# Seven 128-token tiles in the second feed-forward layer, a fourth batch attending over the plain context, and bias columns placed between value chunks

### Which function is being tuned?

```python
# x: (8, 112, 256)   ctx_1024: (8, 375, 256)   everything float32
x = x + L0_xattn(layernorm(x), ctx, ctx, ...)     # 16 heads
x = x + L0_ffn(layernorm(x), ...)                 # top-1 mixture, 8 experts of 112 slots
x = x + L1_xattn(layernorm(x), ctx, ctx, mask, ...)
    # q = x@Wq + bq; k = ctx@Wk + bk; v = ctx@Wv + bv; one head
    # probs = softmax(q k^T / 4 + mask term); context = probs @ v
x = x + L1_ffn(layernorm(x), W1, b1, W2, b2, scale)
    # lt = x[:, 1:17]; even, odd = lt[:, ::2], lt[:, 1::2]
    # m1 = even[:, :4, :, None] * odd[:, :4, None, :]  -> (B, 1024, 256)
    # m2 = even[:, 4:, :, None] * odd[:, 4:, None, :]  -> (B, 256, 1024)
    # h = gelu(x W1^T + scale * x m1^T + b1)
    # out = h W2^T + scale * h m2^T + b2
```

### What does the change do?

The values before the experts are 4 chunks instead of 5, and the 20 one-column products (16 and 4) that make the bias columns stand between them. `RAW` gains batch 2, so 12 chunks are made instead of 15. Behind the experts 2 chunks stand instead of 3, and in the pipeline one in step 2 instead of one each in steps 0 and 1. The product with the plain context goes to bank 2 or 3 instead of bank 5. DVE combines batches 1, 2, 3 in steps 0, 1, 2 and batches 4, 5 in step 3. The second layer runs over 7 tiles of 128 tokens, one behind the first pair and two behind each other; the residual rows are copied to that layout by transfers, and each tile is stored by one transfer.

```diff
+def tiles_behind(p):
+    return (0,) if p == 0 else (2 * p - 1, 2 * p)
-CTX_BEFORE_BIAS, CTX_BEFORE_EXPERTS = 2, 3
-CTX_IN_SECOND = {0: 1, 1: 1}
+CTX_IN_SECOND = {2: 1}
-RAW = (3, 4, 5)
+RAW = (2, 3, 4, 5)
 def combined_in(i):
-    return {0: (1, 2), 4: (6, 7)}.get(i, (i + 2,) if i < 4 else ())
+    return {0: (1,), 1: (2,), 2: (3,), 3: (4, 5), 4: (6, 7)}.get(i, ())
...
 def bias_columns():
-                pe.wait_ge(bq_ready, 1)
                 n = next_bank(spare)
                 o = open_bank("WQKB", n)
+                project_context(1, [k for k in spare if k != n])
                 for side in range(2):
                     for m in range(DT):
                         for k in range(DT):
                             pe.matmul(o[:, DT * side + m:DT * side + m + 1], w_at1[...], bcol[...])
+                    project_context(1, [k for k in spare if k != n])
+                pe.wait_ge(bq_ready, 1)
                 for k in range(DT):
                     mm = pe.matmul(o[0:S, 2 * DT:2 * DT + 1], bq_wide[:, k, :], bcol[:, 3, k:k + 1])
                 mm.then_inc(filled[n], 1)
+                project_context(1, spare)
...
 elif stage == 4 and b in RAW:
-                    o = open_bank(("PC", b), 5)
+                    o = open_bank(("PC", b), 3 - s)
...
-            def second_layer(b):
-                p, x = divmod(b, 2)
-                n = 4 + x
+            def second_layer(t):
+                n = 4 if t == 0 else 5 - t % 2
                 for ft in range(FT):
-                    pe.matmul(o[0:S, 0:D], gT[p % 2][:, ft, x * S:(x + 1) * S], w2f[:, ft, :], ...)
+                    pe.matmul(o[:, 0:D], gT[:, ft, t * P:(t + 1) * P], w2f[:, ft, :], ...)
-            def second_low_rank(b):
-                pe.matmul(bank(n)[0:S, 0:D], vT[p % 2][:, x * S:(x + 1) * S], evenq[:, b, :], ...)
+            def second_low_rank(t):
+                pe.matmul(bank(n)[:, 0:D], vT[:, t * P:(t + 1) * P], evenq[:, t, :], ...)
...
 def place_v(p):                                   # ACT
-                act.activation(vT[p % 2][:, :], o[:, 0:2 * S], ACT.Copy).then_inc(free, 1)
+                for x in range(2):
+                    ins = act.activation(vT[:, ...], o[:, x * S:(x + 1) * S], ACT.Copy, scale=half_rows[:, x:x + 1])
...
 def combine(b):                                   # DVE
+    # the part from gathered rows, add_rows(b), comes one batch earlier for b < BY_PRODUCT
...
-            def finish_ffn(b):
+            def finish_ffn(t):
+                for b in (t, t + 1):
+                    v.wait_ge(ld_rest[b], 16 * len(tile_pieces(b)))
+                v.tensor_tensor(rest[:, t, :], o[:, 0:D], rest[:, t, :], ALU.add).then_inc(free, 1)
...
+            def residual_to_tiles(b):             # SP
+                sp.wait_ge(xb2_ready, b + 1)
+                for lo, hi, t, row in tile_pieces(b):
+                    sp.dma_start(rest[row:row + hi - lo, t, :], xres[lo:hi, b, :]).then_inc(ld_rest[b], 16)
+            def store(t):
+                sp.wait_ge(*drained_at(("F2", t)))
+                sp.dma_start(out.rearrange("b s d -> (b s) d")[t * P:(t + 1) * P], rest[:, t, :])
```

More of the change, by code:

```diff
@@ L91 @@
 FFN_STEPS = FFN_AT + 8
+NTILES = T // P
 QS = 4
@@ L99, in first_of, with tile_pieces @@
     return {0: 0, 1: 1, 3: 2, 5: 3}.get(j)
+def tile_pieces(b):
+    first = b * S
+    cut = min(S, (first // P + 1) * P - first)
+    pieces = [(0, cut, first // P, first % P)]
+    if cut < S:
+        pieces.append((cut, S, first // P + 1, 0))
+    return pieces
+def tiles_behind(p):
+    return (0,) if p == 0 else (2 * p - 1, 2 * p)
 def second_of(i):
@@ L249, in build @@
         hid = [cut(heads, FT * S).rearrange("p (f s) -> p f s", f=FT) for _ in range(2)]
-        evenq = cut(heads, NB * D).rearrange("p (b o) -> p b o", b=NB)
+        rest = heads[:, at[0] - 2 * FT * S:at[0]].rearrange("p (t o) -> p t o", t=NTILES)
+        vT = heads[:, 0:T]
+        evenq = cut(heads, NTILES * D).rearrange("p (t o) -> p t o", t=NTILES)
         odd2 = cut(heads, 2 * DT * 32).rearrange("p (n k j) -> p n k j", n=2, k=DT)
@@ L315, in build @@
         sm1 = cut(late, 4 * NB).rearrange("p (b j) -> p b j", j=4)
-        gT = [cut(late, FT * 2 * S).rearrange("p (f s) -> p f s", f=FT) for _ in range(2)]
-        vT = [cut(late, 2 * S) for _ in range(2)]
+        gT = cut(late, FT * T).rearrange("p (f s) -> p f s", f=FT)
         evp = [cut(late, D) for _ in range(2)]
@@ L322, in build @@
         ubc = [cut(late, 4 * 2 * S).rearrange("p (j s) -> p j s", j=4) for _ in range(2)]
-        outs = [cut(late, D) for _ in range(2)]
+        half_rows = sb("half_rows", [P, 2])
         scale_t = sb("scale_t", [P, 1])
@@ L397, in build @@
         gelu_ready = sem("gelu_ready")
-        stored = [sem(f"out_stored{n}") for n in range(2)]
+        half_rows_ready = sem("half_rows_ready")
+        ld_rest = [sem(f"residual_by_tiles{b}") for b in range(NB)]
+        stored = sem("out_stored")
         dve = sem("dve_step")
@@ L733, in _ @@
                 if e == 0:
-                    project_context(CTX_BEFORE_BIAS, spare)
                     bias_columns()
-                    project_context(CTX_BEFORE_EXPERTS, spare)
                     expert_rows(0)
@@ L802, in attend @@
                                            pT1[s][0:KC, c, :], start=c == 0, stop=c == NKC - 1)
-                    mm.then_inc(filled[5], 1)
+                    mm.then_inc(filled[3 - s], 1)
                 elif stage == 4:
@@ L859, in by_odd_of_hidden @@
                     for q in range(QS):
-                        mm = pe.matmul(o[32 * q:32 * q + 32, 0:2 * S], odd2[:, s, k, :], gT[s][:, DT * q + k, :],
+                        mm = pe.matmul(o[32 * q:32 * q + 32, 0:2 * S], odd2[:, s, k, :], gT[:, DT * q + k, 2 * p * S:2 * (p + 1) * S],
                                        start=k == 0, stop=k == DT - 1, skip_group_check=True)
                 mm.then_inc(filled[n], 1)
-            def second_layer(b):
-                p, x = divmod(b, 2)
-                n = 4 + x
-                o = open_bank(("F2", b), n)
+            def second_layer(t):
+                n = 4 if t == 0 else 5 - t % 2
+                o = open_bank(("F2", t), n)
                 for ft in range(FT):
-                    pe.matmul(o[0:S, 0:D], gT[p % 2][:, ft, x * S:(x + 1) * S], w2f[:, ft, :],
-                              start=ft == 0, stop=False)
-            def second_low_rank(b):
[L873 to L877, removed]
+                    pe.matmul(o[:, 0:D], gT[:, ft, t * P:(t + 1) * P], w2f[:, ft, :], start=ft == 0, stop=False)
+            def second_low_rank(t):
+                read(("LV", (t + 1) // 2))
+                for b in (t, t + 1):
+                    pe.wait_ge(ld_even[b], 64)
+                n = place["F2", t][0]
+                pe.matmul(bank(n)[:, 0:D], vT[:, t * P:(t + 1) * P], evenq[:, t, :],
                           start=False, stop=True).then_inc(filled[n], 1)
@@ L897, in _ @@
                     if p < NPAIR - 1:
[L898 to L901, removed]
-                    else:
[L903 to L906, removed]
+                        for t in tiles_behind(p):
+                            second_layer(t)
+                        for t in tiles_behind(p):
+                            second_low_rank(t)
+                    else:
+                        for t in tiles_behind(p):
+                            second_layer(t)
+                            second_low_rank(t)
                 if i - 4 == NB - 1:
@@ L1056, in _ @@
                 if e == 0:
-                    copy_context_values(CTX_BEFORE_BIAS)
+                    copy_context_values(3)
                     o, free = full("WQKB")
@@ L1060, in _ @@
                     act.activation(bqbk[0:S, :], o[0:S, 2 * DT:2 * DT + 1], ACT.Copy).then_inc(free, 1)
-                    copy_context_values(CTX_BEFORE_EXPERTS)
+                    copy_context_values(1)
                     copy_xT("XE", 0)
@@ L1130, in gelu @@
                         act.wait_ge(pre_ready, 4 * p + ft // 2 + 1)
-                    act.activation(gT[p % 2][:, ft, :], gT[p % 2][:, ft, :], ACT.Gelu, bias=fb1col[:, ft:ft + 1])\
+                    pair = gT[:, ft, 2 * p * S:2 * (p + 1) * S]
+                    act.activation(pair, pair, ACT.Gelu, bias=fb1col[:, ft:ft + 1])\
                        .then_inc(gelu_ready, 1)
             def place_v(p):
+                if p == 0:
+                    act.wait_ge(half_rows_ready, 1)
                 o, free = full(("LV", p))
-                if p >= 2:
-                    act.wait_ge(*filled_at(("F2", 2 * p - 3)))
-                act.activation(vT[p % 2][:, :], o[:, 0:2 * S], ACT.Copy).then_inc(free, 1)
+                for x in range(2):
+                    ins = act.activation(vT[:, (2 * p + x) * S:(2 * p + x + 1) * S], o[:, x * S:(x + 1) * S], ACT.Copy,
+                                         scale=half_rows[:, x:x + 1])
+                ins.then_inc(free, 1)
```

(47 more changed lines are left out.)

### What did one profiled run look like?

One profiled execution on the slowest core, in us unless ns is written; L12 is line 12 of the kernel. 1 busy time (PEld: TensorE's weight loads), 2 busy tenths in 40 slices (PEclk: granted clock), 3 DMA queues, 4 the chain that ended last, 5 costly groups with the idle time before them and its releaser, 6 DMA issues.

```text
span 352.0 us, 8302 instructions
## 1 busy us (share of the span) xinstructions
PE 338.1 (96%) x3259; PEld 267.1 (76%) x3259; DVE 197.5 (56%) x633; ACT 143.6 (41%) x337; POOL 58.3 (17%) x96
## 2 busy tenths in 40 slices
PE   7989999999999999998989999998999999999996
PEld 6556767777777676775879988986778789797875
DVE  4576778867767686856711121217995577351500
ACT  2435545555464545462332221113446665332400
POOL 3200304010101010102200000155853121200000
PEclk9999999999999999999899999999999999999999
DMA  8966161720001000072191999822100110101000
GB/s 217 335 203 235 13 230 15 283 91 3 15 2 45 2 16 2 16 244 71 46 304 43 323 336 337 225 47 60 52 1 3 55 56 2 55 27 54 26 26 26
DMA packets 25015, 36.45 MB, mean 104 GB/s; under 512 B 2613, under 2 KB 21413, under 8 KB 24741
## 3 DMA queue, kind: packets, MB, share of 16 engines
q1 hardware_dynamic: 22290, 32.88, 29.4%
q0 software_dynamic: 768, 1.84, 1.8%
q10 hardware_dynamic: 1920, 1.21, 1.3%
HBM read 32.21 MB, written 3.72 MB: 102 GB/s over the span
## 4 chain that ended last, share of the span: by engine, by line
PE 83%; DVE 9%; DMA 3%; issue 2%; ACT 1%; POOL 0%; ACTq 0%; DVEq 0%; POOLq 0%
PE ps L718 8%; PE ps L869 8%; PE ps L728 8%; PE ps L522 7%; PE ps L847 7%; PE ps L472 6%; PE ps L564 6%; PE ps L543 5%; PE ps L444 4%; PE ps L586 3%; DMA w_in<-in_L_xattn_Wq 2%; PE ps L643 2%; PE ps L538 2%; PE ps L464 2%; PE ps L785 1%
## 5 line engine op out<-in xcount | busy, mean ns | idle before, releaser
L1472 POOL TENSOR_TENSOR rstd<-veps,neghalf 112x1 f32<-112x1 f32 x32 | 19.1, 596 | 151.8 <-DVE veps L1182 151.7
L989 ACT ACTIVATE heads<-ps 125x896 f32<-125x896 f32 x34 | 29.3, 915 | 13.8 <-PE ps L543 13.8
L718 PEld LDWEIGHTS ps<-xT,ring 128*128 128x128 f32 x256 | 29.8, 192 | 2.0 <-ACT xT L942 1.6
L718 PE MATMUL ps<-xT,ring 128*128 128x112 f32 x256 | 30.1, 275 | 1.1 <-ACT xT L942 1.1
L1226 DVE TENSOR_REDUCE mneg<-ps 112x2 f32<-112x750 f32 x32 | 29.7, 927 | 0.0
L728 PE MATMUL ps<-ring,heads 128*112 128x256 f32 x128 | 28.9, 379 | 0.0
L869 PE MATMUL ps<-heads,ring 128*112 128x256 f32 x128 | 28.8, 382 | 0.0
L522 PE MATMUL ps<-heads 32*112 32x375 f32 (+2 forms) x384 | 27.0, 391 | 0.1
L869 PEld LDWEIGHTS ps<-heads,ring 128*112 128x112 f32 x128 | 22.3, 177 | 6.1 <-issue 1.4
L472 PE MATMUL ps<-w_in,ctxT 128*125 128x256 f32 x96 | 25.8, 393 | 0.1
L543 PE MATMUL ps<-heads 32*125 32x224 f32 x384 | 25.6, 354 | 0.0
(11 more groups left out here) (174 smaller groups left out, 590.6 us busy)
## 6 DMA issues: line engine op xcount, KB each, us to landing
ring<-in_L_ffn_W SPq DMA_DIRECT2D x16, 1024.0 KB, 6.9
ctxT<-in_ctxT SPq DMA_DIRECT2D x8, 375.0 KB, 12.1
heads<-in_L_ffn_W SPq DMA_DIRECT2D x2, 1024.0 KB, 9.0
ring<-x_by_odd_rows_dram SPq DMA_DIRECT2D x4, 448.0 KB, 3.7
ring<-in_mask SPq DMA_DIRECT2D x1, 1312.5 KB, 7.2
ctxV<-in_ctx SPq DMA_DIRECT2D x1, 1125.0 KB
expert_in_dram<-eo SPq DMA_DIRECT2D x1, 896.0 KB, 10.5
b2row<-in_L_ffn_b SPq DMA_DIRECT2D x8, 112.0 KB, 7.8
```

Source lines behind the costliest of these rows:

```text
L718: mm = pe.matmul(o[:, f * S:(f + 1) * S], w1e[e % RING][:, k, ft * P:(ft + 1) * P], xT[:, k, e * S:(e + 1) * S], start=k == 0, stop=k == D ...
L989: act.activation(weights(b, step)[0:KC, js.start:js.stop, :], o[0:KC, :, 0:2 * QW], ACT.Exp, scale=DK ** -0.5).then_inc(free, 1)
L1472: g.tensor_tensor(rstd[:, b:b + 1], veps[:, b:b + 1], neghalf[:, b:b + 1], ALU.pow)\
```

### What were the times without the change?

| what | value |
|---|---|
| median time of 3 runs | 353.31 us |
| the profiled execution's own time | 353.73 us |
| its span | 352.0 us |
| PE busy | 338.1 us (96%) |
| DVE busy | 197.5 us (56%) |
| ACT busy | 143.6 us (41%) |
| POOL busy | 58.3 us (17%) |
| chain that ended last, by engine | PE 83%, DVE 9%, DMA 3% |

### Faster or slower?

The edit saved 1.0% of the run time.

The kernel with the change takes 348.82 us (median of 6 runs, 348.42 to 350.28), the kernel before 353.35 us (6 runs): 4.5 us less. The ratio on record is 0.9899, 95% interval 0.9875 to 0.9924; it isn't the quotient of the two medians, which is 0.9872, and would make 3.6 us.

A forecast was written before the change was run, and what follows sets the result against it. PE was taken to bound most places the change acts, except DVE at the start of the pipeline behind the experts. Terms -4.0 - 1.7 + 0.9 - 0.5 = -5.3 us gave 348.0 us, range 346.2 to 350.6 us.

The forecast's parts named there:

- the eighth pass of the second layer: Second layer: one tile costs what one batch did and one of eight goes, 3.55 + 0.43, or 4.0 us saved.
- the copies of the residual and the second masked copy of ACT: Second layer: residual copies and masked ACT copies have several microseconds of PE work to hide behind.
- The gain before the experts: Before the experts: kept clock and dropped chunk give 2.6 us, but PE gains about 1.7 at most before awaiting rows.
- Earlier row additions fill a DVE gap there: 0.5 us: Behind the experts, where DVE is the fuller engine: row additions made earlier fill a DVE gap, saving 0.5 us.
- The fourth batch over the plain context: Batch 2 in RAW adds one product with Wv, 0.9 us, in a PE-bound step; chunks saved behind experts give nothing.
- The strongest adverse case: Behind the experts: less filler idles PE, the clock falls, 6 us added with the earlier dip kept: 355.7 us; slower 0.02.

The follow-up runs named there:

- the fastest kernel: Kernel after with three batches over the plain context and the old order of combining, tiles and bias-column placement kept new: 347.16 us (4 runs), ratio 0.9822.

### Why the time fell by 4.5 us where 5.3 were forecast

**The main cause is the eighth pass of the second layer that is no longer there.** The forecast was 3.55 + 0.43, or 4.0 us, since a tile of 128 tokens streams the same 256 columns per product as one of 112. With the tiles alone put into the kernel before, it took 349.20 us against 353.12 us, 3.9 of the 4.5 us; with everything but the tiles it took 352.47 us, 0.65 us below. From the first product of the first layer to the last addition the traces have 64.84 us with eight batches and 60.99 or 61.00 us in all six traces with seven tiles. A tile's sixteen records took 3.65 us in the chain; half of the 7.09 us of two batches is 3.55 us. In the few executions at a mean granted clock of 1.00 (two to six of each kernel) the tiles alone are worth 3.9 us, the whole change 3.3 us, and everything but the tiles costs 0.5 us. So the 0.65 us by which the medians differ without the tiles isn't shown to come from any part of the change. The Trainium skill, page "TensorE: Matmul & The Clock Gate", section "Step-by-step: what each phase is for", says that throughput goes by the columns of the moving operand; the trace agrees, 382 ns a record with 112 stationary columns and 383 ns with 128. The stretch gained 0.13 us less than forecast, so the copies of the residual and the second masked copy of ACT were hidden, as forecast, to within about that.

**The gain before the experts was there, and was given back.** The forecast had PE reach the experts' rows 1.7 us earlier, held by their landing. PE now does wait for that transfer and starts 4.55 us behind the last scatter in place of 6.54 us. That is 2.0 us. The forecast called 1.7 us the most that could be won, but its own rows (a start at 178.3 us, a request at 174.3 us, at least 1.9 us to land) give 2.1 us. The size was nearly right, but it rests on the clock falling to 0.52 in the profiled execution before. In another execution of the same placement (five chunks, bias columns in one block, the tiles changed) the clock stayed full, and the stretch took 4.85 us: there the placement is worth 0.3 us. With the block put back into the kernel after, the profiled execution kept a full clock and lost nothing (4.45 us), while the median was 350.22 us, with a lower mean clock in most runs. Its average worth isn't settled.

**The step that failed is "Earlier row additions fill a DVE gap there: 0.5 us".** The additions do stand where DVE waits for POOL, and DVE reaches the scores of the first batch 10.3 us behind the last expert's addition and not 11.4 us, but with one batch less combined by then. The same change of order opened new gaps. Combining one batch a step, DVE has to wait for POOL's factor three times, 1.8 us in all; with batches 1 and 2 combined in one step it waited once, 0.7 us. Batches 4 and 5 are then both left for between the scores of batches 0 and 1, and up to the scores of batch 2 the stretch took 22.06 us in place of 20.60 us: 1.5 us lost where 0.5 were to be won. That took back most of what the experts' earlier end had given. It is shown by two kernels with tiles, new placement, three batches over the plain context and a full clock in the stretch: new order 22.02 us and 348.94 us in all, old order 20.61 us and 347.16 us. They also differ in where one chunk stands, by one step. Missing filler isn't the cause at a full clock, since the stretch kept 22 us with it back. Another kernel of the new order with thin filling and a full clock took 21.40 us, so the order's price lies between 0.8 and 1.4 us. The two added waits for POOL make 1.1 us. They are in the traces of all four kernels of the new order and in none of the four of the old one, and DVE stood idle for 2.38 us of the stretch in two kernels of the old order and for 3.33 us in two of the new, all four at a full clock. No run changed the waits alone, so this split is read from the rows. The rest is DVE's own work, 18.23 and 18.25 us in the old order, 18.69 us in the new and 18.07 us in the new with thin filling. Some of it is drawn out beside POOL: in the profiled execution after there are two operations of 0.4 us that took 0.84 and 0.88 us in the chain. The Trainium skill, page "SBUF — State Buffer", section "Who interferes with whom", says that when DVE, in a mode that uses both of its port pairs, meets GpSimd, whoever issues first holds the shared pair for the whole instruction and the other blocks, and that a DVE instruction with both inputs in SBUF contends with a GpSimd one that reads SBUF. The rows fit that: the two stand from 248.25 to 250.05 us, beside POOL's gather and addition from 247.95 to 249.76 us. But no trace shows the mode and no run took POOL's work away, so that share is argued, not shown.

**The fourth batch over the plain context was priced right, but its partner was missed.** The forecast added 0.9 us for the product with Wv. With three such batches in the new kernel, the stretch from the scores of batch 2 to the first layer took 24.82 us, with four 25.77 us: 0.95 us. But that product's bank is new too, and it no longer waits for ACT's copy of another product out of bank 5. With three batches and the old bank the stretch took 25.65 to 25.67 us, so the bank gives back 0.85 us, and the two together cost 0.1 us. The forecast had left the bank out. No run moved the bank alone; that it is the bank is read from the wait, which is there with the old one and gone with the new.

**The sum with measured terms**, profiled execution against profiled execution: -3.85 (tiles) - 1.99 (before the experts) + 1.46 (DVE's stretch) + 0.10 (fourth batch and bank) + 0.63 (a fall of the clock in unchanged code) - 0.2 (tail) = -3.9 us, the difference of the spans. The medians differ by 4.5 us. The strongest adverse case, a fall of the clock behind the experts, did happen in the profiled execution after (about 0.50 from 245 to 247 us) and drew four records for the first batch's scores out to 2.84 us, but DVE had other work until 0.1 us before it took them up, so it did not cost the 6 us that were feared. It did cost in another kernel with the same thin filling and the old order: the clock stood at 0.50 for 8 us, DVE waited 3.1 us for scores, and the stretch took 23.11 us.

### What carries over to other kernels?

Merging 8 passes of 112 rows into 7 of 128 is worth a whole pass wherever the engine behind it is the bound one, and the gain could be read from the rows to 0.15 us. A gain ahead of a stretch that another engine fills is only kept if that engine's order of work lets it through: follow the sum to the next point where the bound engine changes, not to the first event that comes earlier. Before work is spread evenly over the steps of a pipeline, look at what a fuller step had covered: here two batches in one step hid a wait for another engine. And when work moves to another buffer in passing, look for the wait on the old one: here 0.85 us, as much as the product that was added.

### What did the runs show of the hardware?

The granted clock fell in places that differ from one execution to the next of unchanged code. In the windows view of the kernel after it fell ahead of the experts, where the change does nothing, and that view of the kernel before has 1.00 over the same stretch. Kernel after:

```profile
160.00:168.00 8.00, 7.08 (x32) 5.51 (x33) 4.47 (x22) 1.84 (x7) 1.46 (x2) 0.79 0.05 17
```

There the four records of one product of a batch with Wo (L663) took 2.06 us in the chain and 1.13 us before. Most of the scatter between runs of one kernel goes with it: of 20 runs of before, those with a mean clock of 0.999 or 1.0 took 351.41 to 352.13 us, those at 0.994 or 0.995 352.76 to 353.58 us, those at 0.99 353.70 to 354.23 us, and one at 0.985 356.12 us. A profiled execution is one draw of these, so a low clock in its rows is no fixed cost of the place where it stands: five chunks around the same block of one-column products took the last three of them in 4.39 us in the profiled execution before, the clock at 0.52, and in 2.71 us in that of the tiles alone. What PE did before goes with it in the extremes: it was busy 1.95 of 4 us ahead of the 8 us at 0.50, and 4.00 of 4 us in the same stretch of the fastest kernel, whose clock stayed at 1.00. In between it settles nothing: over the same 4 us PE was busy 2.69 us in the kernel after and 3.09 us in the one without the tiles, where the clock then fell to 0.57 and 0.63 over the next 4 us, and 2.85 us in the one with the bias columns in one block, where it stayed at 1.00. The fastest kernel:

```profile
240.00:244.00 4.00, 4.00 (x28) 3.49 (x27) 3.69 (x13) 2.03 (x7) 2.56 (x4) 1.00 0.18 46
```
